# Picked keys' values weighed in 64x64 tiles of two heads each, all 16 heads in one block

### What is the reference?

```python
def _L0_attn_b_ref(x, norm_w, w_q, w_k, w_v, w_out, scorer_w, scorer_b):
    H, HD, W, G = 16, 64, 128, 32          # B, S, D = 2, 1024, 128
    h = x * jax.lax.rsqrt(jnp.mean(x * x, axis=-1, keepdims=True) + EPS) * norm_w
    q, k, v = (proj(w_q), proj(w_k), proj(w_v))
    # windows of W = 128 tokens
    ll = jnp.einsum('bhnqd,bhnkd->bhnqk', qw, kw) * scale
    ll = jnp.where(cm, ll, NEG).reshape(B, H, S, W)
    scores = (jnp.einsum('bsd,do->bso', h, scorer_w) + scorer_b)[..., 0]
    _, idx = jax.lax.top_k(scores, G)      # 32 picked tokens of each row
    kg = jnp.take_along_axis(k, idx[:, None, :, None], axis=2)
    vg = jnp.take_along_axis(v, idx[:, None, :, None], axis=2)
    lg = jnp.einsum('bhsd,bhgd->bhsg', q, kg) * scale
    lg = jnp.where(gmask, lg, NEG)
    attn = jax.nn.softmax(jnp.concatenate([ll, lg], axis=-1), axis=-1)
    o = jnp.einsum('bhnqk,bhnkd->bhnqd', a_loc, vw).reshape(B, H, S, HD)
    o = o + jnp.einsum('bhsg,bhgd->bhsd', attn[..., W:], vg)
    return x + jnp.einsum('bse,ed->bsd', o, w_out)
```

### Which lines change?

The picked products leave `w0` to `w3` and form one block `g` of 16 products, between `s0` and `p1` on TensorE. Each of them uses the 64 partitions that hold its own head and one neighbour in place of all 128. The order of heads in the two output banks changes: heads 0 and 1 of every group go to one bank and heads 2 and 3 to the other. Both banks are therefore complete only after `w3`; ScalarE's copies `o0` and `o1` both wait for that and stand together after `e1`.

```diff
-        STEP = ["pg", "p0", "s0", "p1", "w0", "s1", "p2", "w1", "p3", "s2", "w2", "w3",
+        STEP = ["pg", "p0", "s0", "g", "p1", "w0", "s1", "p2", "w1", "p3", "s2", "w2", "w3",
                 "q0", "q1", "k0", "k1", "v0", "v1", "out"]
 
-        FIRST_STEP = ["s0", "q0", "q1", "s1", "k0", "k1", "pg", "p0", "p1", "w0", "p2", "w1", "p3", "s2", "w2", "w3",
+        FIRST_STEP = ["s0", "q0", "q1", "s1", "k0", "k1", "pg", "p0", "g", "p1", "w0", "p2", "w1", "p3", "s2", "w2", "w3",
                       "v0", "v1", "out"]
 
-        ACT_STEP = ["pg", "p0", "p1", "e0", "p2", "p3", "o0", "e1", "o1", "q0", "e2", "q1", "k0", "k1", "v0", "v1"]
-        ACT_FIRST = ["q0", "q1", "k0", "k1", "pg", "p0", "e0", "p1", "e1", "p2", "p3", "o0", "e2", "o1", "v0", "v1"]
+        ACT_STEP = ["pg", "p0", "p1", "e0", "p2", "p3", "e1", "o0", "o1", "q0", "e2", "q1", "k0", "k1", "v0", "v1"]
+        ACT_FIRST = ["q0", "q1", "k0", "k1", "pg", "p0", "e0", "p1", "e1", "p2", "p3", "e2", "o0", "o1", "v0", "v1"]
...
             def take_output(i, par, k):
 
                 n = i * 2 + par
-                act.wait_ge(o_ready, n * 4 + 2 * k + 2 + CREDIT)
+                act.wait_ge(o_ready, n * 4 + 4 + CREDIT)
                 act.wait_ge(out_ready, n + CREDIT)
-                act.activation(oT[:, 4 * k:4 * k + 4], PS[:, 6 + (par + k) % 2, :].rearrange("p (r t) -> p r t", r=4),
+                act.activation(oT[:, k:PAIRS:2], PS[:, 6 + (par + k) % 2, :].rearrange("p (r t) -> p r t", r=4),
                                ACT.Copy).then_inc(o_taken, 1)
...
+            def out_of(par, g, r):
+
+                return PS[HD_B * (r % 2):HD_B * (r % 2 + 1), 6 + (par + r // 2) % 2, P * g:P * (g + 1)]
+
+            def weigh_picked(i, par):
+
+                n = i * 2 + par
+                pe.wait_ge(o_taken, n * 2 + CREDIT)
+                pe.wait_ge(out_taken, n + CREDIT)
+                pe.wait_ge(t_taken, t_index(i, par, "pg") + 1)
+                pe.sem_inc(pe_met, 1)
+                for g in range(4):
+                    for r in (0, 2, 1, 3):
+                        two = slice(HD_B * (r // 2), HD_B * (r // 2 + 1))
+                        pe.matmul(out_of(par, g, r), vg[two, par, g, r], pgT[two, g], start=g == 0, stop=False, skip_group_check=True)
+
             def weigh(i, par, g):
 
-                n = i * 2 + par
-                if g == 0:
-                    pe.wait_ge(o_taken, n * 2 + CREDIT)
-                if g == 2:
-                    pe.wait_ge(out_taken, n + CREDIT)
                 pe.wait_ge(t_taken, t_index(i, par, f"p{g}") + 1)
-                bank = PS[:, 6 + (par + g // 2) % 2, :]
-
-                def half(r):
-                    c = P * (2 * (g % 2) + r // 2)
-                    return bank[HD_B * (r % 2):HD_B * (r % 2 + 1), c:c + P]
-
                 for r in range(4):
-                    pe.matmul(half(r), vg[:, par, g, r], pgT[:, g], start=g % 2 == 0 and r < 2, stop=False, skip_group_check=True)
-                for r in range(4):
-                    mm = pe.matmul(half(r), vw[:, par, 4 * g + r], pT[:, 4 * g + r], start=False, stop=True, skip_group_check=True)
+                    mm = pe.matmul(out_of(par, g, r), vw[:, par, 4 * g + r], pT[:, 4 * g + r], start=False, stop=True, skip_group_check=True)
                 mm.then_inc(o_ready, 1)
```

More of the change, by code:

```diff
@@ L1179, in windows_b @@
         vg_ready, vg_copied = sem("vg_ready"), sem("vg_copied")
-        sp_met, dve_met = sem("bsp_met"), sem("bdve_met")
+        sp_met, dve_met, pe_met = sem("bsp_met"), sem("bdve_met"), sem("bpe_met")
         block = ctx.enter_context(nc.Block())
         UNITS = [(0, 6), (6, 6), (12, 4)]
-        STEP = ["pg", "p0", "s0", "p1", "w0", "s1", "p2", "w1", "p3", "s2", "w2", "w3",
+        STEP = ["pg", "p0", "s0", "g", "p1", "w0", "s1", "p2", "w1", "p3", "s2", "w2", "w3",
                 "q0", "q1", "k0", "k1", "v0", "v1", "out"]
-        FIRST_STEP = ["s0", "q0", "q1", "s1", "k0", "k1", "pg", "p0", "p1", "w0", "p2", "w1", "p3", "s2", "w2", "w3",
+        FIRST_STEP = ["s0", "q0", "q1", "s1", "k0", "k1", "pg", "p0", "g", "p1", "w0", "p2", "w1", "p3", "s2", "w2", "w3",
                       "v0", "v1", "out"]
-        ACT_STEP = ["pg", "p0", "p1", "e0", "p2", "p3", "o0", "e1", "o1", "q0", "e2", "q1", "k0", "k1", "v0", "v1"]
-        ACT_FIRST = ["q0", "q1", "k0", "k1", "pg", "p0", "e0", "p1", "e1", "p2", "p3", "o0", "e2", "o1", "v0", "v1"]
+        ACT_STEP = ["pg", "p0", "p1", "e0", "p2", "p3", "e1", "o0", "o1", "q0", "e2", "q1", "k0", "k1", "v0", "v1"]
+        ACT_FIRST = ["q0", "q1", "k0", "k1", "pg", "p0", "e0", "p1", "e1", "p2", "p3", "e2", "o0", "o1", "v0", "v1"]
         NTI = len([name for name in STEP if name[0] in "pqkv"])
@@ L1460, in step @@
                         scores(i1, par1, int(name[1]))
+                    elif name == "g":
+                        weigh_picked(i, par)
                     elif name[0] == "w":
```

### What did one profiled run look like?

How to read it: one execution, slowest core, us unless ns; L and a number is a source line. 1 busy time by engine, 2 the same in 40 slices (tenths; PEclk the granted TensorE clock), 3 DMA queues, 4 the chain that set the end, 5 groups by cost and what they waited for, 6 DMA issues and landing times. The chain is left out here.

```text
span 718.6 us, 14159 instructions
## 1 busy us (share of the span) xinstructions
PE 593.6 (83%) x4868; PEld 368.3 (51%) x4868; DVE 530.0 (74%) x901; ACT 366.3 (51%) x651; POOL 128.3 (18%) x221
## 2 busy tenths in 40 slices
PE   1707799999999999981166899999999999999962
PEld 1403334333343333340134577888888888878751
DVE  7578887687877877158858498888888888887826
ACT  2420276676776777753013365555555555555422
POOL 9520113223132231333630000000000000000004
PEclk9967999999999999995558699999999999999985
DMA  2098546163361622000300000000000000000002
GB/s 73 7 297 230 109 100 136 50 141 85 77 131 49 144 51 46 4 0 16 117 0 1 9 8 1 7 8 6 6 6 6 6 6 6 6 6 6 1 1 59
DMA packets 26755, 36.22 MB, mean 50 GB/s; under 512 B 5220, under 2 KB 13028, under 8 KB 26724
## 3 DMA queue, kind: packets, MB, share of 16 engines
q1 hardware_dynamic: 26724, 35.82, 19.8%
HBM read 22.55 MB, written 7.34 MB: 42 GB/s over the span
## 5 line engine op out<-in xcount | busy, mean ns | idle before, releaser
L508 DVE TENSOR_REDUCE neg<-PS 128x1 f32<-128x640 f32 (+7 forms) x176 | 172.7, 1026 | 47.8 <-PE PS L602 47.2
L554 ACT ACTIVATE probs<-PS 128x512 f32<-128x512 f32 (+1 forms) x304 | 158.6, 580 | 83.8 <-PE PS L614 81.0
L599 PE MATMUL PS<-k,q 128*128 128x512 bf16 (+3 forms) x384 | 100.0, 340 | 25.2 <-DVEq L493 16.8
L614 PE MATMUL PS<-q,k 128*128 128x512 bf16 (+3 forms) x384 | 97.7, 328 | 2.1 <-ACT probs L554 1.7
L482 POOL TENSOR_SCALAR_AFFINE_SELECT probs<-probs 128x128 f32<-128x128 f32 (+2 forms) x176 | 61.1, 348 | 213.4 <-ACT probs L554 208.0
L632 PE MATMUL PS<-probs,vb 128*32 128x512 f32 (+3 forms) x768 | 81.8, 498 | 3.9 <-POOL probs L482 3.1
L847 POOL TENSOR_TENSOR xs<-xs,w_bias 128x1024 f32<-128x1024 f32 x4 | 9.3, 2337 | 342.0 <-DVEq L828 342.0
L599 PEld LDWEIGHTS PS<-k,q 128*128 128x128 bf16 x384 | 33.6, 100 | 68.4 <-DVE neg L508 34.7
L1250 DVE TENSOR_REDUCE nmax<-PS 128x6 f32<-128x960 f32 (+1 forms) x48 | 50.1, 1044 | 15.4 <-PE PS L1413 15.4
L614 PEld LDWEIGHTS PS<-q,k 128*128 128x128 bf16 x384 | 30.9, 97 | 58.1 <-ACT probs L554 48.9
L1352 ACT ACTIVATE pr<-pr 128x960 f32<-128x960 f32 (+1 forms) x48 | 43.9, 914 | 30.6 <-DVE pr L1256 30.5
(11 more groups left out here) (187 smaller groups left out, 855.3 us busy)
## 6 DMA issues: line engine op xcount, KB each, us to landing
q<-q_dram SPq DMA_DIRECT2D x48, 192.0 KB
k<-k_dram SPq DMA_DIRECT2D x16, 576.0 KB
k_dram<-parts SPq DMA_DIRECT2D x6, 768.0 KB, 8.7
vb<-va SPq DMA_DIRECT2D x8, 512.0 KB
q_dram<-parts SPq DMA_DIRECT2D x2, 768.0 KB, 6.0
xs<-in_L_attn_a_x_dram SPq DMA_DIRECT2D x2, 512.0 KB, 4.6
out_dram<-xs SPq DMA_DIRECT2D x4, 256.0 KB, 2.3
hw<-bhT SPq DMA_DIRECT2D x14, 64.0 KB, 1.8
```

The costliest lines, as they stand in the source:

```text
L508: dve.tensor_reduce(neg[:, par, h0:h0 + nh, t], src, X, ALU.max, negate=True).then_inc(max_drained, 1)
L554: act.activation(probs[:, at % PROB_SLOTS, 0:nh * w], PS[:, 4 + at % SCORE_BANKS, 0:nh * w], ACT.Exp).then_inc(exped, 1)
L599: mm = pe.matmul(PS[:, bank, at:at + ws], q1[:, par, h, P * t:P * (t + 1)], k1[:, par, h, s0:s0 + ws], start=True, stop=not last)
L614: mm = pe.matmul(PS[:, 4 + at % SCORE_BANKS, n * w:(n + 1) * w], k2[:, par, h0 + n, P * j:P * (j + 1)], q2[:, par, h0 + n, lo:lo + w], sta ...
```

### What were the times without the change?

| what | value |
|---|---|
| time, median of 3 runs | 720.22 us (718.78 to 720.28) |
| profiled execution's own time | 720.31 us |
| its span | 718.6 us |
| TensorE products (PE) busy | 593.6 us (83%) |
| VectorE (DVE) busy | 530.0 us (74%) |
| ScalarE (ACT) busy | 366.3 us (51%) |
| picked products, L1444 | 512 instructions, 41.9 us busy |
| products with the window's values, L1446 | 512 instructions, 39.3 us busy |
| granted TensorE clock, 540 to 620 us | 1.00 |

### Faster or slower?

The kernel now needs 1.4% more time.

The changed kernel takes 730.0 us (median of 4 runs, 729.49 to 730.51) against 719.5 us before (718.71 to 720.28). The ratio is 1.0142, 95% interval 1.0127 to 1.0157: 10.5 us slower.

What follows compares the result with a forecast made beforehand. The prediction took a chain from the second scores through VectorE, the third exponential and q1's copy to bound the step. A delay of 0.8 us in 14 steps, 11 us over 720.2, gave 731 us, range 722 to 741.

Steps and rivals of the forecast that it cites:

- The second unit's scores start a chain through VectorE and ScalarE that sets the step: Windowed attention, step about 18.1 us: second scores feed VectorE, then the third exponential, q1's copy, k1, v1 and output.
- In the old kernel this chain, and not TensorE, is the limit: Repeating windowed-attention step before the change: TensorE looks full, but a chain through three engines sets the 18.1 us.
- TensorE saves 0.5 to 0.9 us per step, 30 to 45 ns for each small instruction: Picked products on TensorE: 32 small ones were to take 1.0 to 1.4 us per step, against 1.9 us before.
- The saving turns into waiting for q1's copy: TensorE's 0.5 to 0.9 us per step was to be lost waiting for ScalarE's copy that frees k1's bank.
- The second scores come 0.8 us later, in 14 of 16 steps, so 11 us: Small products ahead of the second scores: 1.2 + 0.1 - 0.48 = 0.8 us per step, 11 us over 720.2.
- The new order on ScalarE, both output copies together, costs nothing: ScalarE swap: both output copies were to fit before q0's copy at 571.46, at no cost.
- If the small products didn't overlap by rows, the time would be 741 us: Alternative case on TensorE: 1.9 us of small products stand ahead of the second scores, about 741 us; no separate chance given.

### Why was the prediction right?

The main cause of the slowdown is the place of the block. All 32 instructions of the picked products stand ahead of the second scores, where only 8 stood, so VectorE starts on those scores 6.33 us into a step in place of 5.58. With the same block, and the eight products of `w0` that followed it, moved behind the second scores, the kernel takes 710.7 us: 19 us less than the changed kernel and 9 us less than the kernel before.

- **The second unit's scores start a chain through VectorE and ScalarE that sets the step**: right for the slowdown. From VectorE's start on the second unit to the third exponential it is 6.65 us when nothing else holds it, in the changed kernel and in three others (its block at full height, its q1 copy ahead of the exponential, and the old kernel with later scores); from that exponential to the end of the step it is 5.8 to 5.9 us in every kernel but one. That one has q1's copy ahead of the exponential, and it takes 717.1 us with the scores as late as ever. The old tiles with the second scores 0.60 us later, and nothing of the change, take 727.6 us.
- **In the old kernel this chain, and not TensorE, is the limit**: this was only half of it. In the old kernel two paths end within 0.1 us of each other. The exponential can start 6.65 us after VectorE's start on the second unit, at 12.23 us, and 1.7 to 1.8 us after q0 starts on TensorE, behind q0's copy, at 12.24 and 12.32 us in turn; it starts at these. Bringing the old kernel's second scores forward left the time where it was (ratio 1.000). I had named only the first path, which was enough for a change that lengthens it. In the kernel at 710.7 us the two paths meet again: 5.01 + 6.65 = 11.66 us for the one, and the exponential starts at 11.68 and 11.76 in turn.
- **TensorE saves 0.5 to 0.9 us per step, 30 to 45 ns for each small instruction**: inside both ranges, though the sum behind them lacked a term. The block takes 1.03 us, 32 ns each, against 1.90 us (59 ns each) for full-height products in the same place, a factor of 1.84. By the prediction's sum this should save 0.87 us, near the high end; TensorE reaches q0 at 9.98 us in place of 10.54, only 0.56 us earlier. What the sum left out is that the block stands between two groups of one tile shape, which puts two more changes of tile shape into a step: with the block at full height TensorE reaches q0 at 10.85 us, 0.31 us later than in the old kernel, though the picked products take the same 1.9 us in both. One reading behind the estimate was off as well: the key projection's 2.1 us for 16 full-height instructions are 131 ns each and not 115. The output product's 1.78 us for 16 are 111, so the comparison with the scores' 85 ns still holds. The Trainium skill's page "TensorEngine Tiling (Array Packing)", section "Theoretical Speedup", gives up to 2x where a small dimension is at most 64; going from two tiles to four, this case's 1.84 agrees with it.
- **The saving turns into waiting for q1's copy**: right. TensorE gains 0.56 us up to q0 and then loses 1.28 us up to the end of the step, 1.19 us of which is the wait of k1. The difference is the 0.72 us by which a step grew.
- **The second scores come 0.8 us later, in 14 of 16 steps, so 11 us**: right in kind, and the size is in part luck. The sum was 1.2 us for the block, 0.1 us for one more wait, less 0.48 us for the group that stood there. The block measured 1.03 us and the extra 0.20 us: the groups around it (the mask ahead, the turn and `w0` behind) last 0.09, 0.06 and 0.05 us longer up to the next one's start. One term was 0.17 us too large, the other 0.10 us too small, and they nearly cancel. VectorE starts 0.75 us later; of this the step shows 0.72 us, as the exponential had stood behind q0's copy for the rest. Thirteen steps at 0.72 and one at 0.74 make 10.0 us; 10.5 us were measured.
- **The new order on ScalarE, both output copies together, costs nothing**: right in the steps that repeat. q0's copy starts 1.20 and 1.28 us in turn after the q0 product in both kernels. The two output copies end just as it starts, so they fit with nothing to spare; the kernel at 710.7 us has the same two copies together. Only in the last two steps, in which nothing stands between `w3` and the output product, does it show: that product waits 1.2 us for the copies in place of 0.7.
- **If the small products didn't overlap by rows, the time would be 741 us**: too low. The changed kernel with full-height products in its block took 744.5 us. The block took 1.90 us, as I had put it, but each of the 13 steps grew by 1.57 us over the old kernel's and not by 1.5, the first step, which the sum left out, by 0.87, and in the profiled execution the windows began 1.4 us later than in that of the old kernel, which isn't a matter of the block.

### What carries over to other kernels?

A saving on the busiest engine is worth only what the engines behind it let through. Before work is gathered into one block, look at what stands behind the block in the queue and who waits for it: here 1 us of cheap products ahead of scores that VectorE needed cost 10 us, and the same block behind them saved 9 us. In an in-order queue, a copy that frees a bank shouldn't stand behind an instruction that may wait; one swap on ScalarE took 13 us off the changed kernel.

### What did the runs show of the hardware?

**A change of tile shape goes with a pause.** The timeline of TensorE's weight loads after shows, in these rows, an idle stretch at every change of shape and none between the first two groups, which have the same:

```profile
563.65 0.47 PEld L1426 LDWEIGHTS PS<-ident,prg 128*128 128x128 f32 x4
564.09 0.47 PEld L1426 LDWEIGHTS PS<-ident,pr 128*128 128x128 f32 x4
564.72 0.84 PEld L1409 LDWEIGHTS PS<-kT,qT 64*128 64x128 f32 x12 [0.17 <-issue]
565.74 0.11 PEld L1413 LDWEIGHTS PS<-mw,identb 128*128 128x128 bf16 x2 [0.17 <-issue]
566.25 0.86 PEld L1443 LDWEIGHTS PS<-pgT,vg 64*64 64x64 f32 x32 [0.40 <-issue]
567.28 0.42 PEld L1426 LDWEIGHTS PS<-ident,pr 128*128 128x128 f32 x4 [0.17 <-issue]
```

The loads pause for 0.17 us or more. (They can also pause without such a change, for 0.24 us ahead of the output product.) On the products, the mask's group ahead of a turn of the same shape lasts 0.42 us from its start to the next group's (561.62 to 562.04 before), and ahead of the block 0.51 us (565.74 to 566.25 after), so a change costs about 0.1 us there. The semaphore wait at a group's head isn't the reason by itself: in the old kernel eight products of `w2` last 0.44 us up to `w3`, which waits on a semaphore too but has the same shape, with no pause of the loads, and eight of `w0` last 0.54 us up to the scores (563.05 to 563.59), which have another. The Trainium skill's page "TensorEngine Tiling (Array Packing)", section "Key Properties", says that changing the tiling mode drains TensorE; the pauses agree with that. Over a whole step it comes to more: bringing the old kernel's second scores forward adds one such change, as putting them later does, and TensorE reaches q0 0.16 us later in both; the full-height block adds two, and TensorE reaches q0 0.31 us later. That these delays are the changes themselves is read from the rows and wasn't isolated.

**Overlap by rows and by columns multiplies.** Float32 instructions over the full 128x128 array and 128 columns come about every 110 ns (four of a turn in 0.43 us, 563.76 to 564.19), full-height ones in two column tiles every 59 ns, and 64x64 ones in four tiles every 32 ns.
